# The expert stage of a two-layer transformer kernel, with its LayerNorm, router and way back to the tokens rebuilt

**Profiler page.** The page is one execution under the profiler, slowest core; times in us unless marked ns, Lnnn a source line. Parts: engine busy times, 40 slices in busy tenths (PEclk is TensorE's granted clock), DMA queues, the critical chain, the costliest instruction groups (busy, mean ns, idle before and its releaser), DMA issues.

```text
span 540.2 us, 10866 instructions
## 1 busy us (share of the span) xinstructions
PE 403.4 (75%) x4190; PEld 261.3 (48%) x4191; DVE 305.2 (56%) x646; ACT 218.6 (40%) x411; POOL 119.9 (22%) x132
## 2 busy tenths in 40 slices
PE   3797999999999917985988746036799952667755
PEld 2463555555555514653566546012476641435544
DVE  7454576776766146354344477543377753486871
ACT  5312566565665603330222204133154534665641
POOL 4700000101101050006500048520001013254542
PEclk9957799999999967897999965656699985789985
DMA  5412220111211750001223211000000000000001
GB/s 141 63 16 44 39 50 17 32 47 47 67 33 54 233 182 1 0 2 34 66 86 107 68 50 39 19 0 2 1 5 4 4 1 2 0 0 21 20 11 29
DMA packets 23446, 22.11 MB, mean 41 GB/s; under 512 B 2720, under 2 KB 17824, under 8 KB 23400
## 3 DMA queue, kind: packets, MB, share of 16 engines
q1 hardware_dynamic: 22376, 19.36, 13.5%
q0 software_dynamic: 1024, 2.10, 1.3%
HBM read 12.78 MB, written 6.31 MB: 35 GB/s over the span
## 4 chain that ended last, share of the span: by engine, by line
PE 59%; DVE 14%; issue 8%; ACT 8%; POOL 6%; DMA 3%; SPq 1%; DVEq 1%; ACTq 0%; POOLq 0%
PE ps L696 12%; PE ps L745 6%; PE ps L687 6%; PE ps L1113 5%; POOL arena L1072 4%; PE ps L1258 3%; PE ps L1427 2%; PE ps L1105 2%; PE ps L1786 2%; PE ps L1806 2%; POOL lnt L294 2%; PE ps L1441 1%; DMA arena<-arena 1%; ACT arena L1521 1%; PE ps L1277 1%
## 5 line engine op out<-in xcount | busy, mean ns | idle before, releaser
L834 DVE TENSOR_REDUCE arena<-ps 128x2 f32<-128x512 f32 x128 | 82.9, 688 | 54.0 <-PE ps L687 53.6
L687 PE MATMUL ps<-arena 32*128 32x256 f32 x512 | 91.2, 441 | 3.6 <-DMA arena<-arena 2.1
L899 ACT ACTIVATE arena<-ps 128x512 f32<-128x512 f32 x128 | 69.6, 594 | 50.6 <-PE ps L696 50.6
L696 PE MATMUL ps<-arena 32*128 32x256 f32 x512 | 81.9, 415 | 0.9 <-ACT arena L679 0.9
L696 PEld LDWEIGHTS ps<-arena 32*128 32x128 f32 x512 | 53.6, 192 | 26.9 <-issue 19.2
L687 PEld LDWEIGHTS ps<-arena 32*128 32x128 f32 x512 | 57.9, 204 | 10.2 <-DVE arena L834 4.1
L745 PE MATMUL ps<-arena 128*9 128x256 f32 (+1 forms) x512 | 40.3, 388 | 0.0
L1113 PE MATMUL ps<-hT,weights 128*128 128x512 f32 (+1 forms) x64 | 33.3, 659 | 0.0
L1072 POOL DMA_INDIRECT arena<-slot_results,arena x16 | 20.5, 1280 | 54.3 <-DMA slot_results<-arena 49.7
L1786 PE MATMUL ps<-wmod,arena 128*128 128x352 f32 x64 | 25.7, 553 | 4.3 <-ACT arena L1856 3.5
L486 POOL TENSOR_TENSOR x<-x,h 128x256 f32<-128x256 f32 x8 | 5.8, 727 | 97.0 <-DMA h<-mod_rows 97.0
(11 more groups left out here) (263 smaller groups left out, 758.2 us busy)
## 6 DMA issues: line engine op xcount, KB each, us to landing
arena<-arena SPq DMA_DIRECT2D x34, 64.0 KB
bc<-mod_rows SPq DMA_DIRECT2D x8, 256.0 KB, 3.1
weights<-in_wgu SPq DMA_DIRECT2D x8, 256.0 KB, 3.8
slots<-zeros SPq DMA_DIRECT2D x8, 256.0 KB, 6.8
arena<-slots SPq DMA_DIRECT2D x16, 128.0 KB, 2.2
slot_results<-arena SPq DMA_DIRECT2D x16, 128.0 KB, 1.8
x<-in_x SPq DMA_DIRECT2D x4, 256.0 KB, 4.7
weights<-in_wdn SPq DMA_DIRECT2D x2, 512.0 KB, 7.0
```

Of the source, the lines that this page charges most:

```text
L687: return pe.matmul(NAT_BANK[(4 * group + j) % 3][:, qt * SEQ:(qt + 1) * SEQ], qp[32 * r_:32 * r_ + 32, b // 2, g, at + qt * P:at + (qt + 1 ...
L696: return pe.matmul(T_BANK[(4 * group + r_) % 3][:, kt * SEQ:(kt + 1) * SEQ], kp[32 * r_:32 * r_ + 32, b // 2, g, at + kt * P:at + (kt + 1) ...
L834: dve.tensor_reduce(by_head[:, :, NAT_ROWS[j], g2], NAT_BANK[fill % 3].rearrange("p (t k) -> p t k", t=TPB), AX_X, ALU.max).then_inc(s["na ...
L899: act.activation(prob[fill % 8], T_BANK[fill % 3], ACT.Exp, scale=SCALE).then_inc(s["exp"], 1)
```

**Timings so far.**

| | us |
|---|---|
| time, median of 3 runs | 541.26 (530.54 to 545.58) |
| the profiled execution's own time | 541.9 |
| its span | 540.2 |
| PE busy (TensorE matmul) | 403.4 (75%) |
| DVE busy (VectorE) | 305.2 (56%) |
| ACT busy (ScalarE) | 218.6 (40%) |
| POOL busy (GpSimd) | 119.9 (22%) |
| granted TensorE clock, mean | 0.845 |

**Reference program.**

```python
def _L0_ffn_ref(hidden_states, router_w, gate_up_proj, down_proj, shared_gate_w, shared_up_w, shared_down_w):
    hidden = hidden_states.reshape(-1, h)                 # 2048 tokens x 128, after LayerNorm and modulation
    logits = hidden @ router_w.T                          # 16 experts
    top_vals, top_idx = jax.lax.top_k(logits, 1)
    ...
    scores = jax.nn.sigmoid(scores)
    routed_in = hidden[None, :, :] * scores.T[:, :, None]
    gate_up = jnp.einsum('nth,nhf->ntf', routed_in, gate_up_proj)
    gate, up = jnp.split(gate_up, 2, axis=-1)
    routed_out = jnp.einsum('ntf,nfh->nth', up * jax.nn.silu(gate), down_proj)
    expert_sum = routed_out.sum(axis=0)
    shared = jax.nn.silu(hidden @ shared_gate_w.T) * (hidden @ shared_up_w.T) @ shared_down_w.T
    return (shared + expert_sum).reshape(b, s, h)
```

**Patch.**

- LayerNorm before the experts: batches 0 to 5 are folded, normalised and modulated on GpSimd inside the attention loop, the last two on VectorE between the first gated products of the shared MLP. The first two chunks are transposed, and the first two up products of the shared MLP issued, among the last steps of attention on TensorE.
- Router: its matmuls stand behind the first shared chunk; VectorE's slot arithmetic is cut into three parts between products; the scaling of the rows by the score goes from VectorE to ScalarE, 16 instructions. Layer 1's modulation and the rounding of its weights go from behind the experts to between the products of chunks 1 to 3 on VectorE.
- Results: each slot row carries its token's number as a 129th word (unused slots carry a number past the last token). Each finished tile is scattered from SBUF to its tokens' rows in DRAM with one indirect DMA, 32 in all, with a bounds check; when all have landed, four direct loads fetch the rows in token order.
- Experts: the loops are unrolled, the expert numbers of a pair are loaded into registers once, and the gated product, second transpose and down product of a pair are issued one pair later.

```diff
@@ rows and results
-        slot_dram = nc.dram_tensor("slots", (SLOTS, P), F32).ap()
-        y_dram = nc.dram_tensor("slot_results", (SLOTS, P), F32).ap()
+        slot_dram = nc.dram_tensor("slots", (SLOTS, ROW), F32).ap()
+        y_dram = nc.dram_tensor("routed", (TOK, P), F32).ap()
...
-        def pool_gather(pool):
-            m = moe
-            for p in range(2):
-                pool.wait_ge(m["y_stored"][p], 16 * NGROUP // 2)
-            for t in range(NT):
-                pool.indirect_dma_start(gathered[:, t, :], None, y_dram,
-                                        bass.IndirectOffsetOnAxis(ap=pos_i[:, t:t + 1], axis=0)).then_inc(m["gathered"][2 * t // NT], 16)
+        def pool_return(pool):
+
+            m = moe
+            for i in range(NGROUP):
+                pool.wait_ge(m["y"], i + 1)
+                for k in range(GT):
+                    t = GT * i + k
+                    pool.indirect_dma_start(y_dram, bass.IndirectOffsetOnAxis(ap=slot_token[:, t, :], axis=0),
+                                            ex_y[:, i, k, :], None, bounds_check=TOK - 1, oob_is_err=False).then_inc(m["y_stored"], 16)
+            pool.wait_ge(m["y_stored"], 16 * CAP)
+
+        def sp_routed(sp):
+            sp.wait_ge(moe["y_stored"], 16 * CAP)
+            for c in range(NCHUNK):
+                sp.dma_start(routed[:, 4 * c:4 * c + 4, :],
+                             y_dram[512 * c:512 * (c + 1), :].rearrange("(t p) e -> p t e", p=P)).then_inc(s_x[c], 16)
@@ LayerNorm in pool_attention
                 pool.tensor_tensor(xs, xs, y_att[b % 2], op=ALU.add).then_inc(s["y_added"], 1)
+                if b and b - 1 < LN1_TURNS - 1:
+                    ln1_fold(pool, b - 1, TPB)
+                    pool_ln1_root(pool, b - 1, TPB)
+                    ln1_apply(pool, b - 1)
...
+        def ln1_normalise(eng, b):
+            s = ln[1]
+            eng.wait_ge(s["root"], min(b + 1, LN1_TURNS))
+            for t in range(TPB * b, TPB * b + TPB):
+                eng.tensor_scalar(h[:, t, :], x[:, t, :], lnt[:, 1, t:t + 1], lnt[:, 7, t:t + 1],
+                                  ALU.subtract, ALU.mult).then_inc(s["xn"], 1)
+
+        def ln1_modulate(eng, b, nb=1):
+            s = ln[1]
...
+            eng.tensor_tensor(hb, hb, spread(2), op=ALU.mult).then_inc(s["xn"], 1)
+            eng.wait_ge(s["xn"], LN1_XN * b + TPB * nb + 1)
+            eng.tensor_tensor(hb, hb, spread(1), op=ALU.add).then_inc(moe["h_ready"], nb)
@@ the end of pe_attention
             pe_values(pe, 4 * NB - 1, 1)
+            pe.wait_ge(s["nat_read"], 16 * NB)
+            pe_h_transpose(pe, 0)
+            pe_h_transpose(pe, 1)
             pe_o_T(pe, NB - 1)
...
+            pe_shared_up(pe, 0, 0)
             pe_on_T(pe, NB - 1)
+            pe_shared_up(pe, 0, 1)
             pe_out(pe, NB - 1)
@@ scaling
-            dve.tensor_tensor(h_scaled, h[:], score.unsqueeze(2).to_broadcast([P, NT, P]), ALU.mult).then_inc(m["scaled"], 1)
+            for t in range(4 * part_, 4 * part_ + 4):
+                act.activation(h_scaled[:, t, 0:P], h[:, t, :], ACT.Copy, scale=score[:, t:t + 1]).then_inc(moe["scaled"], 1)
@@ dve_shared
-            chunk(0)
-            dve_pick(dve)
-            chunk(1)
-            dve_scale(dve)
-            dve_slots(dve)
-            with dve.Fori(2, 4) as c:
-                chunk(c)
+            last = LN1_TURNS - 1
+            ln1_fold(dve, last, 2 * TPB)
+            dve.wait_ge(l0["o_read"], NB)
+            dve.sem_inc(m["sh_out"], 1)
+            gated(0, 0)
+            ln1_normalise(dve, NB - 2)
+            ln1_normalise(dve, NB - 1)
+            gated(0, 1)
+            ln1_modulate(dve, NB - 2, 2)
+            gated(0, 2)
+            gated(0, 3)
+            result(0)
+            dve_pick(dve)
+            gated(1, 0)
+            dve_slots(dve, 0)
+            gated(1, 1)
+            dve_slots(dve, 1)
+            gated(1, 2)
+            gated(1, 3)
+            dve_mod_scales(dve, 1)
+            result(1)
+            dve_slots(dve, 2)
+            for f in range(FT):
+                gated(2, f)
+                dve_ffn_up_weights(dve, f)
+            result(2)
+            dve_mod_gates(dve, 1)
+            for f in range(FT):
+                gated(3, f)
+                dve_ffn_down_weights(dve, f)
+            result(3)
@@ experts
-            staged(pe, [(0, t_in), (1, gate_up), (2, t_act), (3, down)], NGROUP, 4, 2)
+            in_stages([(0, t_in), (1, gate_up), (3, t_act), (4, down)])
...
-            staged(act, [(1, silu), (2, act_T)], NGROUP, 2, 3)
+            in_stages([(1, silu), (3, act_T)])
...
-            staged(dve, [(0, slot), (4, result), (1, gated)], NGROUP, 2, 3)
+            in_stages([(0, slot), (2, gated), (5, result)])
```

More of the change, by code:

```diff
@@ L42 @@
 FT = SF // P
+GR = 128
+GPT = P // GR
+GT = 2
 CAP = 32
+NGRAN = CAP * GPT
 SLOTS = CAP * P
-GT = 2
 NGROUP = CAP // GT
+ROW = P + 1
+PADS = 4 * P
 W1 = 352
@@ L137, in build @@
         r = Region()
-        h_scaled = r.take(NT * P).rearrange("p (t e) -> p t e", t=NT)
-        gathered = h_scaled
+        h_scaled = r.take(NT * ROW).rearrange("p (t e) -> p t e", t=NT)
+        token_no = h_scaled[:, :, P:ROW].bitcast(I32)
+        routed = arena[:, 0:NT * P].rearrange("p (t e) -> p t e", t=NT)
         shared = r.take(NT * P).rearrange("p (t e) -> p t e", t=NT)
@@ L146, in build @@
         q_max, q_scale, q_inv = (r.take(6 * P // QB) for _ in range(3))
-        expert = r.take(CAP, I32)
+        expert = r.take(NGRAN, I32)
         assert r.at <= STACKS_AT
@@ L163, in build @@
         part_tiles, tiles, end, start, start_slot = (r.take(E) for _ in range(5))
[L164 to L169, removed]
+        tile_no = r.take(NGRAN * E).rearrange("p (i e) -> p i e", i=NGRAN)
+        past = r.take(NGRAN * E)
+        tile_no_i = past.bitcast(I32).rearrange("p (i e) -> p i e", i=NGRAN)
+        past = past.rearrange("p (i e) -> p i e", i=NGRAN)
+        expert_f, expert_c = r.take(NGRAN), r.take(NGRAN)
         ex_y = r.take(CAP * P).rearrange("p (g t e) -> p g t e", g=NGROUP, t=GT)
-        slot_in = [r.take(GT * P).rearrange("p (t e) -> p t e", t=GT) for _ in range(4)]
+        slot_in = r.take(CAP * ROW).rearrange("p (t e) -> p t e", t=CAP)
+        slot_token = slot_in[:, :, P:ROW].bitcast(I32)
         slot_T, ex_silu, ex_act, ex_T = ([r.take(GT * P).rearrange("p (t e) -> p t e", t=GT) for _ in range(2)]
@@ L454, in sp_attention @@
                 sp.dma_start(w_dn[:, e, :], wdn_in[:, e, :]).then_inc(moe["weights"], 16)
-            sp.wait_ge(moe["zero"], 1)
-            for q in range(8):
-                sp.dma_start(slot_dram[q * 512:(q + 1) * 512, :].rearrange("(p a) e -> p (a e)", p=P), zeros[:])\
+            sp.wait_ge(moe["zero"], 2)
+            for q in range(SLOTS // PADS):
+                sp.dma_start(slot_dram[q * PADS:(q + 1) * PADS, :].rearrange("(p a) e -> p (a e)", p=P), zeros[:])\
                     .then_inc(moe["zeroed"], 16)
-        WEIGHT_LOADS = 14
+        WEIGHT_LOADS, SHARED_LOADS = 10, 4
         def pool_front(pool):
@@ L489, in pool_attention, with ln1_fold @@
                 pool.tensor_tensor(xs, xs, y_att[b % 2], op=ALU.add).then_inc(s["y_added"], 1)
+                if b and b - 1 < LN1_TURNS - 1:
+                    ln1_fold(pool, b - 1, TPB)
+                    pool_ln1_root(pool, b - 1, TPB)
+                    ln1_apply(pool, b - 1)
+        def ln1_fold(eng, turn, tiles_):
+            s, n = ln[1], LN1_FOLD * turn
+            ts = slice(TPB * turn, TPB * turn + tiles_)
+            eng.wait_ge(s["stat"], TPB * turn + tiles_)
+            mean_e, var_e, mean_o, var_o = (stats[:, ts, i] for i in (1, 2, 4, 5))
+            mean2, mean, diff, varsum, sq, quarter, var = (lnt[:, i, ts] for i in range(7))
+            eng.tensor_tensor(mean2, mean_e, mean_o, op=ALU.add).then_inc(s["fold"], 1)
+            eng.tensor_tensor(diff, mean_e, mean_o, op=ALU.subtract).then_inc(s["fold"], 1)
+            eng.tensor_tensor(varsum, var_e, var_o, op=ALU.add).then_inc(s["fold"], 1)
+            eng.wait_ge(s["fold"], n + 3)
+            eng.tensor_scalar(mean, mean2, 0.5, None, ALU.mult).then_inc(s["fold"], 1)
+            eng.tensor_tensor(sq, diff, diff, op=ALU.mult).then_inc(s["fold"], 1)
+            eng.tensor_scalar(varsum, varsum, 1.0 / P, EPS, ALU.mult, ALU.add).then_inc(s["fold"], 1)
+            eng.wait_ge(s["fold"], n + 6)
+            eng.tensor_scalar(quarter, sq, 0.25, None, ALU.mult).then_inc(s["fold"], 1)
+            eng.wait_ge(s["fold"], n + 7)
+            eng.tensor_tensor(var, varsum, quarter, op=ALU.add).then_inc(s["fold"], 1)
@@ L928, in act_attention @@
             act_o_out(act, NB - 1)
+            act_hT_out(act, 0)
             act_oT_out(act, NB - 1)
[L932 to L960, removed]
+            act_hT_out(act, 1)
+        def pe_h_transpose(pe, c):
+            pe.wait_ge(moe["h_ready"], 2 * c + 2)
+            if c >= 2:
```

(148 more changed lines are left out.)

286 lines of the change are left out of this document (129 added, 157 removed).

**Predicted.** TensorE was taken to bound attention and the shared chunks, with three waits around them, and GpSimd's scatters to pace the pairs. Adding ending near 322 against about 347 us gave 25 us, less 5 us allowance: 521 us, range 508 to 533.

**Effect.** The kernel now needs 4.4% less time.

The kernel takes 510.5 us (median of 4 runs, 509.32 to 512.22) against 539.36 us of the kernel before on the same chip (4 runs, 530.54 to 545.58). The ratio is 0.956, with a 95% interval of 0.944 to 0.968: faster by about 29 us. The forecast was 521 us, with a range of 508 to 533 us.

What follows compares the result with a forecast made beforehand.

Steps and rivals of the forecast that it cites:

- Experts begin near 256 us: Start of the experts, 271.1 us before: predicted near 256 us, from a filled gap behind attention and shorter shared-stage waits.
- 12 us for the hole: TensorE idles 12.3 us behind attention until LayerNorm gives it rows; GpSimd's LayerNorm and two early up products save 12 us.
- 5 for the slots: Shared stage: TensorE waits 6.8 us on VectorE's row scaling and slots; cutting that up and using ScalarE saves about 5 us.
- 2 given back: Shared stage: weight rounding, now between the products of the last two chunks, takes back about 2 us.
- 13 us to the first pair's scatter, 41 us of scatters, 2.5 us to land, 3 us of loads, 7 us of adding, 322 us: From the experts' begin to the end of adding: these steps, paced by GpSimd, end near 322 us against about 347 us.
- The scatters' overlap with the pairs: Behind the experts' begin: 32 scatters run beside the pairs, replacing 16 indirect DMAs one behind the other after them.
- 30 us of tail: Before the change, last store to last gathered row: another 30 us behind the pairs, mostly 16 indirect DMAs in sequence.
- about what TensorE needs for a pair: Expert pairs: GpSimd's scatters take 2.5 us a pair, about TensorE's need, so GpSimd sets the pace.
- 5 us taken off for slower GpSimd instructions and stalls in attention: Allowance of 5 us against the paper gain, for GpSimd slowed beside a busy VectorE and stalls in attention.
- 25 us on paper: Whole gain before the allowance: adding ends near 322 us against about 347 us.
- A bounds-checked scatter of 2.2 us: Scatters to scattered rows: some 2.2 us each instead of 1.26 us, 32 lasting 70 us; chance of slower 0.04.
- The 545 us given for it: Kernel time predicted, about 545 us, if bounds-checked scatters cost some 2.2 us each.

**Why the prediction was right in its time and where a step of it was wrong.**

**The main cause.** From attention's last output product to the start of the last add it is 25.3 us less than before, and 14.7 us of that are gained before the experts begin: TensorE's hole behind attention went from 12.3 to 4.5 us, and the slot arithmetic and scaling no longer stop it for 6.8 us; so the scatter of the rows to slots begins at 231.0 us instead of 246.1 us. With the LayerNorm put back behind attention, and with it the transposes and first two up products of the shared MLP, the experts began 11.9 us later and the time rose from 510.5 to 518.4 us. Counted from attention's first output product, which work moved into attention's last batch doesn't shift, these are 13.5 us instead of 14.7 us and 10.7 us instead of 11.9 us.

The other 10.6 us lie behind the experts' begin: from their first transpose to the start of the last add it was 74.4 us and is 63.8 us. About half of that has two causes in the change, each enough by itself: TensorE loads a pair's expert numbers once instead of twice, and the results are scattered beside the pairs instead of gathered behind them. The change also issues a pair's gated product, second transpose and down product one pair later, the later gating below. With none of the three this stretch is 69.0 us, with the single load alone 62.9 us, with the scatters and later gating alone 63.3 us. The 5.4 us between 74.4 and 69.0 us need none of them: 1.2 us lie in the pairs and 4.2 us behind them, where the 16 gathers take 16.4 us instead of 20.5 us.

**Experts begin near 256 us (12 us for the hole, 5 for the slots, 2 given back): right, 256.04 us.** The terms are near, but the path differs at its end. The prediction had the shared chunks set this point; in the trace the first pair waits 2.2 us for its slots, because the scatter starts 2.8 us after the slots are known, when ScalarE has scaled the last rows.

**13 us to the first pair's scatter, 41 us of scatters, 2.5 us to land, 3 us of loads, 7 us of adding, 322 us: right as a sum, 320.5 us.** Measured were 11.0, 42.6 to the start of the last scatter (1.07 us on average, and 0.30 us of issue), 2.1 from there to its landing, 2.9 and 5.8 us. GpSimd did set the end.

**The scatters' overlap with the pairs taken as what shortens the tail: wrong in the cause.** The prediction set 30 us of tail against scatters that run beside pairs, with "about what TensorE needs for a pair" at 2.5 us. TensorE needs 1.75 us. That a pair's numbers are loaded into registers once stood in the list of changes, and was given no price; a line of the trace before held it, 32 loads of 0.55 us in TensorE's queue. With the gathers put back and the gating not later the kernel took 509.95 us, as fast as with scatters and later gating; with the second load put back on top of that 516.18 us; and with the second load put back beside the scatters 510.63 us. So with fast pairs the scatters earn next to nothing (1.2 us with the gating not later): pairs done at 288 us, followed by 16 gathers and two transfers, end where 32 scatters end that were started at 267 us. With slow pairs they earn 5.3 us together with the later gating. The later gating brought nothing on the whole: without it the pairs lasted 0.7 us longer, and the adding ended 2.1 us sooner behind attention. The forecast of the end held all the same, because GpSimd's scatters set it whether a pair takes 1.75 or 2.3 us; that the gain would have been there without them was not foreseen.

**5 us taken off for slower GpSimd instructions and stalls in attention: the mis-sized term.** GpSimd's LayerNorm of six batches doesn't slow attention: from its output product of the first batch to that of the seventh it is 100.2 us before, after, and with the LayerNorm put back behind attention. The slower scatters did cost 32 times 0.11 us above 0.96 us, 3.5 us, and the shorter adding, first pair and landing gave that back. Without the allowance the forecast would have been 516 us. What is left is luck, as far as the runs tell: of the 30.1 us between the profiled spans the change accounts for 24.9 us, beside 25 us on paper. Another 1.6 us lie ahead of attention's first output product, which the profiled executions with the change reached at 80.5 to 85.4 us and that of the kernel before at 87.0 us. The other 3.6 us are layer 1's, mostly its feed-forward part in unchanged code, which varied from 55.4 to 59.1 us among executions.

**A bounds-checked scatter of 2.2 us, the way to a slower kernel: did not come.** One takes 0.98 us and 0.30 us of issue, as the unchecked one did (0.96 and 0.30 us). The 545 us given for it are also 5 to 6 us below the prediction's own terms: 32 times 0.94 us more on top of 521 us is 551 us.

**Not isolated:** the slot arithmetic in parts, the scaling on ScalarE and the early rounding were not undone one by one. For the rounding the traces show this much: the 16 gathers take 20.5 us before, with VectorE's rounding beside them, and 16.1 to 16.7 us in the three kernels with gathers put back, where the rounding is long over. That it's the rounding's doing is read from the traces, not tested.

**What to carry to other kernels.**

Before an overlap is credited with a tail, ask how long the work is that it is to hide behind: two remedies for one tail (shorter work, or transfers beside it) need not add up, and only runs that undo them singly and together show which of them the time rests on. Register loads in TensorE's queue are not counted as busy, yet here each cost about half a microsecond of a pair; where the chain says "issue" between matmuls, look at the queue's own instructions. And a hole that ends in a LayerNorm can be filled by doing the finished batches' share earlier, on an engine with time to spare.

**What the runs showed of the hardware.**

GpSimd's indirect DMAs take longer, 2.0 to 3.0 us instead of 0.98 us, beside some of VectorE's instructions. The timeline of the kernel after, VectorE and GpSimd, behind the pairs:

```profile
287.62 0.98 POOL L1129 DMA_INDIRECT routed<-arena  x1 [0.30 <-issue]
...
288.40 2.28 DVE L1145 TENSOR_TENSOR arena<-arena,bc 128x2048 f32<-128x2048 f32 x1
...
288.90 2.64 POOL L1129 DMA_INDIRECT routed<-arena  x1 [0.30 <-issue]
290.72 2.29 DVE L1147 TENSOR_TENSOR x<-x,arena 128x2048 f32<-128x2048 f32 x1
291.85 2.02 POOL L1129 DMA_INDIRECT routed<-arena  x1 [0.30 <-issue]
294.17 0.98 POOL L1129 DMA_INDIRECT routed<-arena  x1 [0.30 <-issue]
```

Two scatters that fall on VectorE's long products and adds, both of whose inputs lie in SBUF, take 2.64 and 2.02 us, and each ends 0.86 us after the VectorE instruction that was under way; their neighbours take 0.98 us. In the kernel before two gathers met the same two instructions and took 3.02 and 2.02 us. Beside VectorE's copies out of PSUM in the pairs, scatters keep their 0.98 us. The Trainium skill, "GPSIMD Engine Reference", section "Key points", says that GpSimd shares its SBUF interfaces with VectorE and is in contention with instructions that have two SBUF inputs; these lines agree, for the issue of an indirect DMA too; no run here changed VectorE's inputs alone, so that it is these is not tested.
